# Attention and feed-forward block: products and sums of a key block in one run, and the sums of later values carried by GpSimd

## The chip, the cores and the metric

The kernel runs on one core of one Trainium2 chip. The metric is the device time of one execution in microseconds (us). Five engines work side by side, each through its own list of instructions, and wait for each other on semaphores: TensorE (PE in the rows; PEld is its weight load), VectorE (DVE), ScalarE (ACT), GpSimd (POOL) and SyncE (SP), which issues most of the transfers.

## The reference

One transformer layer over four sequences of 1024 tokens and 512 features: a modulated layer norm, attention with 16 heads of 32 features, a gated residual, then a second modulated norm and a gated feed-forward network with 4-bit weights. What matters here is the attention:

```python
scores = jnp.einsum('bthd,bshd->bhts', q, k)
mask = jnp.tril(jnp.ones((T, T), dtype=scores.dtype))
scores = scores * mask
attn = jax.nn.softmax(scores / T ** 0.5, axis=-1)
out = jnp.einsum('bhts,bshd->bthd', attn, v).reshape(B, T, H * Dh)
```

The mask multiplies the scores. A later key has the score 0 and not minus infinity, so it takes part in the softmax with the weight exp(0 - max). The output of a query is thus the sum over its own and earlier keys of weight times value, plus exp(0 - max) times the sum of the values of all later keys. That sum for each key position is what the kernel calls `vbehind`.

## The kernel before

Three stages follow each other. The first normalises the tokens, projects queries, keys and values and decodes weights. The second is the attention, in which all of the change lies. The third is the output projection and the feed-forward network.

The attention has 16 steps `n`, one for each sequence and group of four heads. Before them runs a short step -1 that prepares the first. Queries lie in two halves of 512 (`HALF`); keys in eight tiles of 128 (`QT`, `SHORT` = 4 to a half). A step goes through 12 blocks (`NBLK`): four key tiles for the first half of the queries, then eight for the second. In a block, the following is done, always for four heads (`GH`):

- TensorE computes the transposed scores of a key tile and the half of the queries, one matmul a head (`transposed_scores`, line 1152), into one of three buffers `ps_st`.
- ScalarE takes the exponential of each into `probsT` (line 1301), one of three buffers of four heads.
- On the four blocks at the diagonal of each half GpSimd sets the probabilities of later keys to zero (`masked`, line 1084).
- TensorE, two blocks behind (`LAG`), multiplies values and probabilities into `ps_o` (line 1174) and ones and probabilities into `ps_sum` (line 1172), four matmuls of 32 array columns each, one a head, which run side by side; each is two passes in the trace. This is `products(at, sums)`.
- For the step after, TensorE also computes the scores with queries in rows (`row_scores`, line 174), 40 units a step, three or four a block, into three buffers `ps_r`; VectorE takes each unit's maximum (`maximum`, lines 187 and 190) and, twice a step, turns the maxima into the rows that are stacked under the queries (`row_maxima`, lines 204 and 206).

Six small results a step (`MISC`) go through the same three `ps_r` buffers: the maxima turned by TensorE and read by ScalarE (blocks 1 and 5), exp(0 - max) spread over the features (`weight`, blocks 2 and 8, lines 1189 and 1271, into `e0`), and the sums of the values behind each key (`behind`, blocks 9 and 10, line 1193). A `behind` matmul sums within a tile only; ScalarE adds the sum of all tiles behind, tile by tile, each waiting for the one before (line 1282).

GpSimd's `add_masked` (lines 1091 to 1094) then makes `total`, the count of later keys times their weight, and `rest`, their values times it. When the last product of a half is done, VectorE reads out: `attn` is `ps_o` plus `rest`, `total` is `ps_sum` plus `total` (lines 1327 and 1328). It inverts the sums by a reduction that transposes, a reciprocal of 16 columns and a transposition back (lines 1336 to 1340). GpSimd multiplies (line 1099), ScalarE and GpSimd split the result into two parts (lines 1290 and 1105), and SyncE stores them.

The order on each engine is that of the code. On TensorE a block reads: scores of head 0, a unit, scores of head 1, the products of two blocks before, a unit, scores of head 2, the sums, a unit, scores of head 3, the remaining unit if there are four, the small result if there is one. A unit waits until the result three places before it in the row of `ps_r` results has been read; scores wait for the exponential three before; the first products of a half wait until `ps_o` has been read out.

In step 15 there are no units and no next step; the first output projection and the norm behind it are placed between its blocks.

Of the kernel before, what the change touches and what calls it, by code (L numbers as in the profile page):

```python
# [5 lines left out]
ALU = mybir.AluOpType  # L6
# [8 lines left out]
P = 128  # L15
# [42 lines left out]
def adaln_block(nc, x_in, wq_in, wk_in, wv_in, wo_in, gu_packed, gu_scales, dn_packed, dn_scales, c_in, wmod_in, out):  # L58
# [33 lines left out]
    with ExitStack() as whole:  # L92
# [786 lines left out]
        with ExitStack() as ctx:  # L879
# [66 lines left out]
            vb_self = sem("vb_self")  # L946
# [7 lines left out]
            inv_self = sem("inv_self")  # L954
# [105 lines left out]
            def _(pool):  # L1060
# [48 lines left out]
                for n in range(-1, STEPS):  # L1109
                    for blk in range(NBLK):  # L1110
# [15 lines left out]
                        if n >= 0 and blk == 8:  # L1126
                            low_attention(n, 0)
                        if n < STEPS - 1 and blk == 11:
                            add_masked(n + 1, 0)
# [4 lines left out]
            def _(pe):  # L1134
# [82 lines left out]
                for n in range(-1, STEPS):  # L1217
                    for blk in range(NBLK):
# [20 lines left out]
                        if blk in MISC and (n >= 0 if blk < 3 else n < STEPS - 1):  # L1239
                            misc(n, MISC[blk])  # L1240
# [12 lines left out]
            def _(act):  # L1253
                def misc(n, key):
# [12 lines left out]
                    elif what == "weight":  # L1267
                        wait(act, rest_done, rest_no(n, 1 - half))
                        if n < 0:
                            act.wait_ge(ones_done, 2 * GH)  # L1270
                        ins = act.activation(e0[:], bank[:], ACT.Exp)
                    else:
                        wait(act, rest_done, rest_no(n, 1))
                        for t in range(SHORT - 1, -1, -1):
                            tile, r = half * SHORT + t, SHORT - 1 - t
                            if r:
                                act.wait_ge(vb_self, 2 * (SHORT - 1) * (n + 1) + (SHORT - 1) * (1 - half) + r)
                            elif half == 0:
                                act.wait_ge(misc_read, misc_no(n, ("behind", 1)) + 1)
                            elif n < 0:  # L1280
                                act.wait_ge(table_done, 3)
                            ins = act.activation(vbehind[:, tile * P:(tile + 1) * P], bank[:, t * P:(t + 1) * P], ACT.Identity,
                                                 bias=vbehind[:, (tile + 1) * P:(tile + 1) * P + 1])
                            if t:
                                ins.then_inc(vb_self, 1)
# [28 lines left out]
            def _(dve):  # L1314
# [7 lines left out]
                def read_out(n, half):  # L1322
# [5 lines left out]
                    dve.tensor_tensor(total[half][:], ps_sum[:], total[half][:], ALU.add).then_inc(o_read, 1)  # L1328

                def invert(n, half):  # L1330


                    own = Count(inv_self, 2 * (2 * n + half))
                    dve.wait_ge(o_read, 2 * (2 * n + half + 1))
                    wait(dve, inv_done, 2 * n + half)
                    own(dve.tensor_reduce(few[:], total[half][:].rearrange("p (c i) -> p c i", i=SQ), AX_X, ALU.max, apply_transpose=True))
                    dve.wait_ge(inv_self, own.upto())
                    own(dve.reciprocal(few[:], few[:]))
                    dve.wait_ge(inv_self, own.upto())
                    dve.transpose(total[half][:].rearrange("p (c i) -> p c i", i=SQ), few[:].unsqueeze(2).broadcast_to([P, HALF // SQ, SQ])).then_inc(inv_done, 1)  # L1340

# [23 lines left out]
                for n in range(-1, STEPS):  # L1365
                    for blk in range(NBLK):
                        if 0 <= n < STEPS - 1:
                            for u in UNITS_OF[blk]:
                                maximum(dve, result_bank(("rows", n + 1, u)), n + 1, u)
                            if blk == SHORT - 1:  # L1370
                                row_maxima(dve, n + 1, 0, (misc_done, misc_no(n, ("max", 1)) + 1))
                        if n >= 1 and blk == LAG - 1:
                            read_out(n - 1, 1)
                            invert(n - 1, 1)
# [6 lines left out]
                        if n >= 0 and blk == SHORT + LAG - 1:  # L1381
                            read_out(n, 0)
                            invert(n, 0)
# [8 lines left out]
                invert(STEPS - 1, 1)  # L1392
# [619 lines left out]
```

## Time and profile before

| | us |
|---|---|
| median of 3 runs (1907.8 to 1908.63) | 1907.89 |
| profiled execution, its own time | 1907.08 |
| span of the profiled execution | 1905.3 |

In the profiled execution TensorE is busy for 1781.6 us, VectorE for 1227.8, ScalarE for 900.4 and GpSimd for 797.2. The attention's steps run from 384.9 us to about 1143 us of the span. A busy time is the sum of an engine's instructions with overlaps counted once. A matmul's duration in the rows holds its way through the array, too, so that neighbouring matmuls overlap: what one costs in a dense run is the distance between its start and the next one's start, not its duration. An idle time stands in brackets at the end of a row with what ended it.

### The profile page before, as it was taken

The page shows a single profiled execution, that of the slowest core. Times are in us where ns is not written, and L with a number is a line of the kernel's source. Part 1 is how long each engine was busy: PE and PEld are TensorE (multiplying, and loading weights), DVE is VectorE, ACT ScalarE, POOL GpSimd, SP SyncE. Part 2 cuts the span into 40 slices and gives each one's busy share as a digit, 9 for nine tenths or more (in the row PEclk, how much of TensorE's full clock was granted, in tenths as well). Part 3 has the DMA queues.
Part 4 walks back from the last instruction along what each step waited for, and adds up shares of the span by engine and source line. Part 5 has one row for each costly group of instructions (what it writes and reads, how often), then busy time and mean ns, then how long its engine had stood idle before and what let it go on. Part 6 is the DMA issues. An engine that isn't in the chain of part 4 may idle for free. (4 is left out here: it accounts for less than half of the span.)

```text
span 1905.3 us, 30530 instructions
## 1 busy us (share of the span) xinstructions
PE 1781.6 (94%) x9562; PEld 1171.8 (62%) x9562; DVE 1227.8 (64%) x2664; ACT 900.4 (47%) x1742; POOL 797.2 (42%) x724
## 2 busy tenths in 40 slices
PE   7999999799999999999999977989898989899986
PEld 6787787544444444444444435867686868677765
DVE  6646678457777777777777643565656565666664
ACT  2222322255555555555555533444444444444553
POOL 3100000133333333333333324666565757575675
PEclk9989999889999999999999997999999999999998
DMA  7556645734444555444444225111111121202000
GB/s 274 199 184 219 224 170 195 217 82 116 116 116 120 122 121 122 113 114 113 115 110 109 69 64 138 34 62 34 63 34 62 33 66 29 72 22 72 1 23 23
DMA packets 156316, 198.83 MB, mean 104 GB/s; under 512 B 14194, under 2 KB 80754, under 8 KB 155646
## 3 DMA queue, kind: packets, MB, share of 16 engines
q1 hardware_dynamic: 155646, 196.48, 36.2%
q8 instruction: 65, 1.06, 0.2%
q14 instruction: 93, 0.76, 0.1%
q10 hardware_dynamic: 512, 0.53, 0.1%
HBM read 117.78 MB, written 78.66 MB: 103 GB/s over the span
## 5 line engine op out<-in xcount | busy, mean ns | idle before, releaser
L1301 ACT ACTIVATE probsT<-ps_st 128x512 f32<-128x512 f32 (+3 forms) x768 | 343.7, 491 | 303.1 <-PE ps_st L1152 261.7
L1695 PE MATMUL bank<-h_part,guT 128*128 128x512 f32 x1408 | 397.4, 405 | 43.4 <-ACT acc L1773 14.2
L1888 DVE SCALAR_TENSOR_TENSOR acc<-bank,gsc,acc 128x512 f32<-128x512 f32 x352 | 263.9, 750 | 213.4 <-ACT acc L1773 139.7
L1695 PEld LDWEIGHTS bank<-h_part,guT 128*128 128x128 f32 x1408 | 269.0, 194 | 119.2 <-DVE acc L1888 22.9
L187 DVE CUSTOM_DVE_ANT_0 ps_r<-ps_r,lower 128x128 f32<-128x128 f32 (+1 forms) x480 | 229.1, 511 | 141.8 <-PE ps_r L174 141.4
L1704 PE MATMUL ps_y<-dnT,act_part 128*128 128x512 f32 x1056 | 306.4, 404 | 13.5 <-POOL act_part L1623 8.3
L1630 POOL TENSOR_TENSOR acc<-acc,second 128x512 f32<-128x512 f32 x176 | 232.3, 1326 | 143.2 <-DVE acc L1888 140.3
L174 PE MATMUL ps_r<-kstack,qstack 96*128 96x512 f32 (+1 forms) x720 | 275.7, 411 | 0.0
L174 PEld LDWEIGHTS ps_r<-kstack,qstack 96*128 96x128 f32 x720 | 131.0, 190 | 230.9 <-issue 111.7
L1152 PE MATMUL ps_st<-qstack,kstack 98*128 98x512 f32 (+2 forms) x768 | 267.3, 365 | 5.1 <-DMA qstack<-cT 5.1
L1704 PEld LDWEIGHTS ps_y<-dnT,act_part 128*128 128x128 f32 x1056 | 201.9, 193 | 66.6 <-POOL act_part L1623 11.8
L1084 POOL TENSOR_SCALAR_AFFINE_SELECT probsT<-probsT 128x512 f32<-128x512 f32 x128 | 81.7, 639 | 341.8 <-ACT probsT L1301 341.8
L190 DVE TENSOR_REDUCE mx<-ps_r 128x1 f32<-128x512 f32 x240 | 155.5, 682 | 55.9 <-PE ps_r L174 55.8
L609 PE MATMUL ps_proj<-h_part,w_part 128*128 128x512 f32 x768 | 190.4, 400 | 1.0 <-DVE h_part L714 1.0
L1773 ACT ACTIVATE second<-bank,gsc 128x512 f32<-128x512 f32 x176 | 121.1, 688 | 119.2 <-PE bank L1695 115.2
L1174 PE MATMUL ps_o<-probsT,v_sb 128*32 128x512 f32 (+3 forms) x1536 | 163.6, 497 | 9.7 <-DVE attn L1327 8.8
L1773 ACT ACTIVATE acc<-bank,gsc 128x512 f32<-128x512 f32 x176 | 119.9, 681 | 111.4 <-PE bank L1695 109.5
L1152 PEld LDWEIGHTS ps_st<-qstack,kstack 98*128 98x128 f32 x768 | 145.2, 191 | 34.5 <-ACT probsT L1301 13.2
L609 PEld LDWEIGHTS ps_proj<-h_part,w_part 128*128 128x128 f32 x768 | 142.9, 189 | 36.3 <-DVE h_part L714 2.2
L1172 PE MATMUL ps_sum<-probsT,ones 128*32 128x512 f32 (+3 forms) x1536 | 163.6, 498 | 0.0
L1623 POOL TENSOR_TENSOR act_part<-acc,act_part 128x512 fp32r<-128x512 f32 x88 | 113.5, 1290 | 94.0 <-ACT act_part L1783 85.0
L1637 POOL TENSOR_TENSOR acc<-acc 128x512 f32<-128x512 f32 x88 | 115.4, 1312 | 14.2 <-POOL acc L1630 13.1
(155 smaller groups left out, 2010.1 us busy)
## 6 DMA issues: line engine op xcount, KB each, us to landing
qstack<-q_hi SPq DMA_DIRECT2D x64, 256.0 KB, 4.4
kstack<-k_hi SPq DMA_DIRECT2D x64, 256.0 KB, 5.4
xh<-in_L_attn_x_dram SPq DMA_DIRECT2D x32, 256.0 KB, 4.1
q_hi<-qk_out SPq DMA_DIRECT2D x32, 256.0 KB, 2.1
q_lo<-qk_out SPq DMA_DIRECT2D x32, 256.0 KB, 2.7
k_hi<-qk_out SPq DMA_DIRECT2D x32, 256.0 KB, 2.1
k_lo<-qk_out SPq DMA_DIRECT2D x32, 256.0 KB, 2.5
v_rows<-v_out SPq DMA_DIRECT2D x32, 256.0 KB, 2.0
```

The costliest lines, as they stand in the source:

```text
L174: ins = pe.matmul(bank[:, a * width:(a + 1) * width], qstack[m % 2][0:STACK_K, h, i * P:(i + 1) * P], kstack[m % 2][0:STACK_K, h, first:fi ...
L187: ins = dve.tensor_tensor_reduce(row, row, lower[:, HALF - valid:HALF], 1.0, 0.0 if i < QT - 1 else LOWEST, ALU.mult, ALU.max, accum_out=to)
L609: ins = pe.matmul(bank[:], w[:, c * P:(c + 1) * P], h, start=(z == 0), stop=(z == 3 * KC - 1))
L1152: pe.matmul(ps_st[u % RING][:, at:HALF], kstack[n % 2][0:ROWS, h, j * P:(j + 1) * P], qstack[n % 2][0:ROWS, h, half * HALF + at:(half + 1) ...
L1172: ins = pe.matmul(ps_sum[rows, cols:HALF], ones[:], probsT[blk % RING][:, h, cols:HALF], start=(j == 0), stop=last)
L1174: ins = pe.matmul(ps_o[rows, cols:HALF], v_sb[n % 2][:, j, rows], probsT[blk % RING][:, h, cols:HALF], start=(j == 0), stop=last)
L1301: act.activation(probsT[blk % RING][:, h, at:HALF], ps_st[u % RING][:, at:HALF], ACT.Exp).then_inc(exp_done, 1)
L1630: pool.tensor_tensor(acc[j % 3][:, w, :], acc[j % 3][:, w, :], second[j % 2][:, w, :], ALU.add).then_inc(summed, 1)
L1695: ins = pe.matmul(span.bank(unit)[:], guT[:, g, o:o + P], h_part[y][:, g, :], start=(y == 0), stop=(y == 1))
L1704: ins = pe.matmul(ps_y[a][:], act_part[x][:, j % 3, a * P:(a + 1) * P], dnT[y][:, j, :], start=(j == 0 and z == 0), stop=(j == IC - 1 and ...
L1773: act.activation(to[:, w, :], span.bank(unit)[:], ACT.Copy, scale=gsc[:, o:o + 1]).then_inc(act_freed, 1)
L1888: dve.scalar_tensor_tensor(out=a, in0=span.bank(unit)[:], scalar=gsc[:, o:o + 1], in1=a, op0=ALU.mult, op1=ALU.add).then_inc(dve_freed, 1)
```

## The change

On TensorE, a block now has all its scores and units first, then products and sums behind each other, then the small result. ScalarE copies the `behind` results whole, 512 columns at a time, and GpSimd adds the first column of the tile behind to each tile (`carry`), seven additions a step at blocks 9 and 10. On VectorE, the inversion is cut into three parts with semaphores of their own, and each part stands behind one of the next block's maxima (blocks 2 and 6); in step 15, which has no maxima, they stand together.

The core of the difference:

```diff
+                def carry(n, half):
+                    pool.wait_ge(misc_read, misc_no(n, ("behind", half)) + 1)
+                    for tile in range(half * SHORT + SHORT - 1, half * SHORT - 1, -1):
+                        done = (QT - 1) * (n + 1) + QT - 2 - tile
+                        if tile < QT - 1:
+                            wait(pool, carried, done)
+                            pool.tensor_tensor(vbehind[:, tile * P:(tile + 1) * P], vbehind[:, tile * P:(tile + 1) * P],
+                                               vbehind[:, (tile + 1) * P:(tile + 1) * P + 1].broadcast_to([P, P]), ALU.add).then_inc(carried, 1)
                 def add_masked(n, half):
+                    pool.wait_ge(carried, (QT - 1) * (n + 1))
...
                         if n >= 0:
-                            transposed_scores(n, blk, 0)
-                            next_unit()
-                            transposed_scores(n, blk, 1)
-                            products(NBLK * n + blk - LAG, sums=False)
-                            next_unit()
-                            transposed_scores(n, blk, 2)
-                            products(NBLK * n + blk - LAG, sums=True)
-                            next_unit()
-                            transposed_scores(n, blk, 3)
+                            for h in range(GH):
+                                transposed_scores(n, blk, h)
+                                if h < GH - 1:
+                                    next_unit()
                         while units:
                             next_unit()
+                        if n >= 0:
+                            products(NBLK * n + blk - LAG, sums=False)
+                            products(NBLK * n + blk - LAG, sums=True)
...
-                        for t in range(SHORT - 1, -1, -1):
...
-                            ins = act.activation(vbehind[:, tile * P:(tile + 1) * P], bank[:, t * P:(t + 1) * P], ACT.Identity,
-                                                 bias=vbehind[:, (tile + 1) * P:(tile + 1) * P + 1])
+                        ins = act.activation(vbehind[:, half * HALF:(half + 1) * HALF], bank[:], ACT.Copy)
...
-                            for u in UNITS_OF[blk]:
+                            for z, u in enumerate(UNITS_OF[blk]):
                                 maximum(dve, result_bank(("rows", n + 1, u)), n + 1, u)
+                                if z < 3 and blk == LAG and n >= 1:
+                                    finish_sums(n - 1, 1, z)
+                                if z < 3 and blk == SHORT + LAG:
+                                    finish_sums(n, 0, z)
...
                             read_out(n - 1, 1)
-                            invert(n - 1, 1)
+                            read_sums(n - 1, 1)
```

`finish_sums(n, half, z)` is `turn_sums` (the reduction) for z = 0, `invert` (the reciprocal) for 1 and `spread_inverses` (the transposition) for 2.

TensorE, block 8 of step 0, before. `ps_st` are transposed scores, `ps_r` units (from line 174) and the `weight` result (from line 1189), `ps_o` products, `ps_sum` sums:

```order
L1152 MATMUL ps_st<-qstack_49,kstack_50 128x512
L174 MATMUL ps_r<-kstack,qstack 128x512
L1152 MATMUL ps_st<-qstack_49,kstack_50 128x512
L1174 MATMUL ps_o<-probsT,v_sb 32x512 x4
L174 MATMUL ps_r<-kstack,qstack 128x512
L1152 MATMUL ps_st<-qstack_49,kstack_50 128x512
L1172 MATMUL ps_sum<-probsT,ones 32x512 x4
L174 MATMUL ps_r<-kstack,qstack 128x512
L1152 MATMUL ps_st<-qstack_49,kstack_50 128x512
L1189 MATMUL ps_r<-cT,pick_r 128x512
```

The same block now, whose lines have moved by 16:

```order
L1168 MATMUL ps_st<-qstack_49,kstack_50 128x512
L174 MATMUL ps_r<-kstack,qstack 128x512
L1168 MATMUL ps_st<-qstack_49,kstack_50 128x512
L174 MATMUL ps_r<-kstack,qstack 128x512
L1168 MATMUL ps_st<-qstack_49,kstack_50 128x512
L174 MATMUL ps_r<-kstack,qstack 128x512
L1168 MATMUL ps_st<-qstack_49,kstack_50 128x512
L1190 MATMUL ps_o<-probsT,v_sb 32x512 x4
L1188 MATMUL ps_sum<-probsT,ones 32x512 x4
L1205 MATMUL ps_r<-cT,pick_r 128x512
```

Products and sums stood between the second and third and between the third and fourth scores, each with wide matmuls on both sides. They now stand together behind the last unit, and the `weight` result follows them.

VectorE, the end of block 1 and the beginning of block 2 of step 1, before. Lines 187 are maxima (each with a row that reads the accumulator), 1327 and 1328 the read-out, 1336 to 1340 the inversion:

```order
L187 ISA ps_r,mx<-ps_r,lower 128x384
L187 ISA mx 128x1
L1327 TENSOR_TENSOR attn<-ps_o,rest 128x512
L1328 TENSOR_TENSOR total<-ps_sum,total 128x512
L1336 TENSOR_REDUCE few<-total 128x16
L1338 RECIPROCAL few<-few 128x16
L1340 STREAM_TRANSPOSE total<-few 128x512
L187 ISA ps_r,mx<-ps_r,lower 128x384
L187 ISA mx 128x1
```

The same place now; 1330 and 1351 are the read-out, 1337, 1342 and 1347 the parts of the inversion:

```order
L1330 TENSOR_TENSOR attn<-ps_o,rest 128x512
L1351 TENSOR_TENSOR total<-ps_sum,total 128x512
L187 ISA ps_r,mx<-ps_r,lower 128x384
L187 ISA mx 128x1
L1337 TENSOR_REDUCE few<-total 128x16
L187 ISA ps_r,mx<-ps_r,lower 128x384
L187 ISA mx 128x1
L1342 RECIPROCAL few<-few 128x16
L187 ISA ps_r,mx<-ps_r,lower 128x512
L187 ISA mx 128x1
L1347 STREAM_TRANSPOSE total<-few 128x512
L187 ISA ps_r,mx<-ps_r,lower 128x512
```

The first maximum of block 2 follows the read-out at once, and a part of the inversion stands behind each maximum of the block.

GpSimd, blocks 8 to 11 of step 0, before: line 1084 masks a diagonal block, 1105 splits the attention, 1091 to 1094 are `add_masked` for the next step:

```order
L1084 AFFINE_SELECT probsT<-probsT 128x4x128
L1105 TENSOR_TENSOR rest<-attn,total 128x512
L1084 AFFINE_SELECT probsT<-probsT 128x4x128 x3
L1091 TENSOR_SCALAR e<-e 128x512
L1093 TENSOR_TENSOR total<-e,count 128x512
L1094 TENSOR_TENSOR rest<-e,vbehind 128x512
```

The same blocks now, with the additions of `carry` at line 1095:

```order
L1085 AFFINE_SELECT probsT<-probsT 128x4x128
L1117 TENSOR_TENSOR rest<-attn,total 128x512
L1085 AFFINE_SELECT probsT<-probsT 128x4x128
L1095 TENSOR_TENSOR vbehind<-vbehind 128x128 x3
L1085 AFFINE_SELECT probsT<-probsT 128x4x128
L1095 TENSOR_TENSOR vbehind<-vbehind 128x128 x4
L1085 AFFINE_SELECT probsT<-probsT 128x4x128
L1103 TENSOR_SCALAR e<-e 128x512
L1105 TENSOR_TENSOR total<-e,count 128x512
L1106 TENSOR_TENSOR rest<-e,vbehind 128x512
```

The three masks of blocks 9, 10 and 11 now have three and four additions between them, ahead of `add_masked`.

## Rows read from the trace of the kernel before

**Rows 1.** The page, part 1: busy us (share), count.

```profile
PE 1781.6 (94%) x9562; PEld 1171.8 (62%) x9562; DVE 1227.8 (64%) x2664; ACT 900.4 (47%) x1742; POOL 797.2 (42%) x724
```

**Rows 2.** Busy time by stretches, 400 to 1050 us.

```profile
core 0: us, PE busy (x) PEld busy (x) DVE busy (x) ACT busy (x) POOL busy (x), PEclk, DMA share, GB/s
400.00:1050.00 650.00, 641.52 (x4400) 299.52 (x4395) 473.41 (x1330) 377.88 (x867) 242.08 (x252) 1.00 0.48 115
```

**Rows 3.** The waits of TensorE, 400 to 1050 us: total, times, longest.

```profile
PE ps_o L1174 <- DVE attn L1327: 8.5, 28, 0.3
```

**Rows 4.** The timeline, TensorE: block 0 of steps 0 and 15 begins.

```profile
start us, us, engine line op out<-in xcount [idle before <-releaser]
384.94 0.79 PE L1152 MATMUL ps_st<-qstack,kstack 98*128 98x512 f32 x1 [5.14 <-DMA qstack<-cT]
...
1081.83 0.62 PE L1152 MATMUL ps_st<-qstack,kstack 98*128 98x512 f32 x2
```

**Rows 5.** The timeline, TensorE, block 8 of step 7.

```profile
739.31 0.40 PE L1152 MATMUL ps_st<-qstack,kstack 98*128 98x512 f32 x1
739.55 0.40 PE L174 MATMUL ps_r<-kstack,qstack 96*128 96x512 f32 x1
739.78 0.39 PE L1152 MATMUL ps_st<-qstack,kstack 98*128 98x512 f32 x1
740.10 1.06 PE L1174 MATMUL ps_o<-probsT,v_sb 128*32 128x512 f32 x8
741.10 0.50 PE L174 MATMUL ps_r<-kstack,qstack 96*128 96x512 f32 x1
741.44 0.39 PE L1152 MATMUL ps_st<-qstack,kstack 98*128 98x512 f32 x1
741.76 1.06 PE L1172 MATMUL ps_sum<-probsT,ones 128*32 128x512 f32 x8
...
743.09 0.40 PE L1152 MATMUL ps_st<-qstack,kstack 98*128 98x512 f32 x1
743.42 0.49 PE L1189 MATMUL ps_r<-cT,pick_r 8*128 8x512 f32 x1
```

**Rows 6.** The timeline, TensorE: 256-column groups in the loop, and at its end.

```profile
724.82 0.64 PE L1174 MATMUL ps_o<-probsT,v_sb 128*32 128x256 f32 x8
725.39 0.50 PE L174 MATMUL ps_r<-kstack,qstack 96*128 96x512 f32 x1
...
1138.53 0.64 PE L1174 MATMUL ps_o<-probsT,v_sb 128*32 128x256 f32 x8
1138.99 0.61 PE L1172 MATMUL ps_sum<-probsT,ones 128*32 128x256 f32 x8
1139.42 0.40 PE L1174 MATMUL ps_o<-probsT,v_sb 128*32 128x128 f32 x8
```

**Rows 7.** The timeline: VectorE's read-out, then TensorE.

```profile
730.99 0.68 DVE L1327 TENSOR_TENSOR attn<-ps_o,rest 128x512 f32<-128x512 f32 x1
...
731.82 1.06 PE L1174 MATMUL ps_o<-probsT,v_sb 128*32 128x512 f32 x8 [0.34 <-DVE attn L1327]
```

**Rows 8.** Groups of instructions, VectorE, 400 to 1050 us.

```profile
L190 DVE TENSOR_REDUCE mx<-ps_r 128x1 f32<-128x512 f32 x224 | 145.1, 682 | 52.2 <-PE ps_r L174 52.2
```

**Rows 9.** The same view, ScalarE.

```profile
L1301 ACT ACTIVATE probsT<-ps_st 128x512 f32<-128x512 f32 x335 | 186.3, 597 | 120.0 <-PE ps_st L1152 100.2 <-issue 18.7
...
L1282 ACT ACTIVATE vbehind<-ps_r,vbehind 128x128 f32<-128x128 f32 x112 | 41.2, 368 | 18.7 <-PE ps_r L1193 16.0
```

**Rows 10.** The timeline, GpSimd and ScalarE, blocks 6 to 9; GpSimd in step 15.

```profile
734.12 1.29 POOL L1099 TENSOR_TENSOR attn<-attn,total 128x512 f32<-128x512 f32 x1 [7.67 <-DVE total L1340]
...
738.07 1.09 POOL L1094 TENSOR_TENSOR rest<-e,vbehind 128x512 f32<-128x512 f32 x1
...
744.02 0.59 ACT L1271 ACTIVATE e<-ps_r 128x512 f32<-128x512 f32 x1
...
1131.21 0.23 POOL L1116 TENSOR_SCALAR var_eps<-mv 128x4 f32<-128x4 f32 x1
```

More of the change, by code:

```diff
@@ L945, in adaln_block @@
             misc_read = sem("misc_read")
-            vb_self = sem("vb_self")
+            carried = sem("carried")
             st_done = sem("st_done")
@@ L953, in adaln_block @@
             o_read = sem("o_read")
-            inv_self = sem("inv_self")
+            few_done = sem("few_done")
+            few_inverted = sem("few_inverted")
             inv_done = sem("inv_done")
@@ L1127, in _ @@
                             low_attention(n, 0)
+                        if n < STEPS - 1 and blk == 9:
+                            carry(n, 1)
+                        if n < STEPS - 1 and blk == 10:
+                            carry(n, 0)
                         if n < STEPS - 1 and blk == 11:
@@ L1327, in read_out, with turn_sums, invert, spread_inverses @@
                     dve.tensor_tensor(attn[:, half, :], ps_o[:], rest[half][:], ALU.add).then_inc(o_read, 1)
-                    dve.tensor_tensor(total[half][:], ps_sum[:], total[half][:], ALU.add).then_inc(o_read, 1)
-                def invert(n, half):
-                    own = Count(inv_self, 2 * (2 * n + half))
+                def turn_sums(n, half):
                     dve.wait_ge(o_read, 2 * (2 * n + half + 1))
                     wait(dve, inv_done, 2 * n + half)
[L1336 to L1339, printed above, removed]
-                    dve.transpose(total[half][:].rearrange("p (c i) -> p c i", i=SQ), few[:].unsqueeze(2).broadcast_to([P, HALF // SQ, SQ])).then_inc(inv_done, 1)
+                    dve.tensor_reduce(few[:], total[half][:].rearrange("p (c i) -> p c i", i=SQ), AX_X, ALU.max, apply_transpose=True).then_inc(few_done, 1)
+                def invert(n, half):
+                    dve.wait_ge(few_done, 2 * n + half + 1)
+                    dve.reciprocal(few[:], few[:]).then_inc(few_inverted, 1)
+                def spread_inverses(n, half):
+                    dve.wait_ge(few_inverted, 2 * n + half + 1)
+                    dve.transpose(total[half][:].rearrange("p (c i) -> p c i", i=SQ), few[:].unsqueeze(2).broadcast_to([P, HALF // SQ, SQ])).then_inc(inv_done, 1)
+                def read_sums(n, half):
+                    dve.wait_ge(o_read, 2 * (2 * n + half) + 1)
+                    dve.tensor_tensor(total[half][:], ps_sum[:], total[half][:], ALU.add).then_inc(o_read, 1)
+                def finish_sums(n, half, z):
+                    if z == 0:
+                        turn_sums(n, half)
+                    elif z == 1:
+                        invert(n, half)
+                    else:
+                        spread_inverses(n, half)
                 def first_residual(a):
@@ L1373, in _ @@
                             read_out(n - 1, 1)
-                            invert(n - 1, 1)
+                            read_sums(n - 1, 1)
+                        if n == STEPS - 1 and blk == LAG:
+                            for z in range(3):
+                                finish_sums(n - 1, 1, z)
+                        if n == STEPS - 1 and blk == SHORT + LAG:
+                            for z in range(3):
+                                finish_sums(n, 0, z)
                         if n == STEPS - 1 and blk in FIRST_WO:
@@ L1382, in _ @@
                             read_out(n, 0)
-                            invert(n, 0)
+                            read_sums(n, 0)
                     if n < STEPS - 1:
@@ L1391, in _ @@
                 read_out(STEPS - 1, 1)
-                invert(STEPS - 1, 1)
+                read_sums(STEPS - 1, 1)
+                for z in range(3):
+                    finish_sums(STEPS - 1, 1, z)
         dnT.append(fsb("dnT1", [P, IC, D], F32R))
```

9 lines of the change are left out of this document (removed).

## The prediction

> **What bounds the kernel now.** The first view is the page: TensorE is busy 94% of the span [rows 1]. Whether that is a limit in the stretch that the change touches, the view of busy time by stretches tells: between 400 and 1050 us, the middle of the attention loop, TensorE is busy 641.5 of 650 us at a granted clock of 1.00 (the 2.4 GHz level); VectorE has 473 and ScalarE 378 [rows 2]. The view of waits, of TensorE alone, then names a single wait in that stretch: 28 times for 0.3 us, on VectorE's read-out of `ps_o`, 8.5 us in all [rows 3]. So TensorE has always something to issue, and a step, from one `ps_st` of block 0 to the next step's, takes (1081.83 - 384.94) / 15 = 46.46 us [rows 4]. What shortens a step must be read from the starts of TensorE's own instructions in the timeline.
>
> Call a scores matmul for the softmax T (line 1152), a unit of row scores U (174), four products O (1174), four sums S (1172). T and U use 128 array columns, O and S 32 columns four times side by side. In an ordinary block [rows 5]: T to U 0.24, U to T 0.23 (739.31, 739.55, 739.78), but T to O 0.32; O to the U behind it 1.00; that U to its T 0.34 instead of 0.23; then T to S 0.32 again, and behind S the same. Entering a group of 32-column matmuls thus costs 0.32 - 0.24 = 0.08, and the first wide matmul behind it 0.34 - 0.23 = 0.11 (its weight load is not hidden). A third part sits inside the 1.00. It shows where a group follows a group: at the very end of the stage O and S of 256 columns stand back to back and O takes 1138.99 - 1138.53 = 0.46, while in the loop O of 256 columns with a U behind it takes 725.39 - 724.82 = 0.57; the S there, with an O behind it, takes 1139.42 - 1138.99 = 0.43 [rows 6]. Leaving costs 0.11 to 0.14, I take 0.125.
>
> **The change, part by part.**
>
> *One run of O and S.* Each block enters and leaves the 32-column form once instead of twice: 0.08 + 0.11 + 0.125 = 0.315 us saved a block, 12 blocks: 3.8 us a step. The two weight matmuls of a step (line 1189, 8 rows) pay an entry too, 743.42 - 743.09 = 0.33 against 0.24 [rows 5]; behind S that entry coincides with the leaving: 2 x 0.1 = 0.2. Instructions are neither added nor dropped on TensorE.
>
> *The wait of rows 3.* O of blocks 2 and 6 waits for the read-out of the half before. Now the last S of that half stands at the end of the block before, and a whole burst of T and U (seven slots, about 7 x 0.235 = 1.6 us; 1.2 us where T has 256 columns and, by estimate, half a slot) stands between it and O. The read-out takes 0.68 [rows 7] and starts as S ends. It is covered, and 8.5 / 14 steps = 0.6 us a step goes.
>
> *What is late next.* T and U now come in a burst without products between. Three buffers hold U's results, so a fourth U waits for VectorE to read the first: it ends 0.40 after its start [rows 5], is read in 0.68 [rows 8] from a few hundredths later, and TensorE goes on about 0.15 after such a read (730.99 + 0.68 to 731.82, [rows 7]): 1.2 to 1.3 us. The fourth U comes six slots behind the first, 6 x 0.235 = 1.4: no wait where T has 512 columns. Where it has 256 its slots are about half as long (an estimate from 512), six slots make 1.05, and the wait is 0.2. Four blocks of a step (5, 7, 9, 11) have four units; 11 has short T's, 9 middling ones, and 7 follows the block in which VectorE now places reduction, reciprocal and transposition between the maxima, so that it starts late. I take 0.5 us a step; the ends are 0 and, if each of the 12 blocks waited 0.25, 3 us. The fourth T of a block needs ScalarE's exponential of the first: 0.40 + 0.60 [rows 9] + 0.15 = 1.15 against five slots or 1.2: covered, by little, in blocks with units.
>
> *VectorE.* The same instructions in another order: 473 / 650 x 46.46 = 33.8 us a step [rows 2] of what would be 42.5. Its pieces of the inverse no longer stand as a block before the maxima of blocks 2 and 6. Cost nothing beyond the 0.5 above; if that cover went, it would be by whole reads of 0.68.
>
> *ScalarE.* Eight additions of 0.37 [rows 9] become two copies of 128x512 out of PSUM, as the 0.59 of line 1271 [rows 10]: 1.8 us less, on an engine busy for 378 / 650 of the time; on no path, worth nothing.
>
> *GpSimd.* Seven 128x128 additions a step are new, and the trace has none. The nearest rows are 0.23 for 4 columns and 1.29 for a 512-column product [rows 10]. I take a quarter of the latter, 0.32, with about 0.08 of waiting: 2.8 us a step, beside 242 / 650 x 46.46 = 17.3. Queued behind them are the masks of blocks 10 and 11, which O needs only two blocks later, and `add_masked` of the next step's first half, whose result VectorE needs at block 5 and ScalarE's exponential of line 1271 at block 2. At 0.32 this is hidden. At 1.29 the seven would take 9.6 us and could hold ScalarE at block 2 for about 1 us a step. I take 0, ends 0 and 1.
>
> *Sum.* A step: -3.8 - 0.2 - 0.6 + 0.5 = -4.1 us. Fourteen steps (1 to 14): -57.4. Step 0 has products in only ten blocks and one of the two waits: -3.15 - 0.2 - 0.3 + 0.5 = -3.15. In step 15 there are no units: four T in a row let the fourth wait for ScalarE, 1.15 - 0.8 = about 0.4 against the 0.3 saved, so 0.1 lost in each of 12 blocks, +1.2. Nothing before 384 us or behind 1143 us changes. Total -57.4 - 3.15 + 1.2 = -59. The profiled execution took 1907.08 us (span 1905.3); the median of the three is 1907.89. 1907.1 - 59 = 1848.
>
> Own range: 0.28 to 0.34 a block and 0 to 1.0 of new waits a step, with the 0.8 of the other two terms, give 3.2 to 4.9 a step, over 15 steps 48 to 73 us: 1834 to 1859.
>
> **Rivals.**
>
> *The hand-over from O to S is not free* (6%). For it: S loads other weights into the same array rows while O streams. Against it: the 0.46 and 0.43 of rows 6. If O kept its 0.125 and S paid 0.11 for its first load, a block saved 0.08: 1.0 + 0.2 + 0.6 - 0.5 = 1.3 us a step, 19 us: 1888. The Trainium skill, TensorE: Matmul & The Clock Gate, "The mechanism" in Part 3, says that a weight load overlaps running matmuls only where it goes to another row group, which here it doesn't; by that rule this case would hold. The trace does not agree at the one place where it shows the two groups together.
>
> *VectorE sets the pace* (7%). Its work comes in bursts with idle time between; for it speaks 33.8 of 42.5 us, against it that every block keeps a run of 32-column matmuls, up to 1.9 us, in which it catches up. With the upper end of 3 us of waits a step: 4.1 - 2.5 = 1.6 us a step, 24 us: 1883.
>
> *Slower* (3%). The inverse of half 0 is now spread over the maxima of block 6 and ends later there. Behind it on GpSimd stand the scaling and `add_masked` (734.12 to 739.16, 5.0 us), and behind that ScalarE's exponential of line 1271 at block 8, today at 744.02, 4.9 us later [rows 10]; ScalarE would stand there with T's exponentials queued behind it, and TensorE after two more T's. The place is passed once a step. The blocks between become about 1 us shorter and the inverse 1.5 us later, so 2.4 us of the 4.9 are left; beyond that each us of delay costs one. From 2.4 + 4.1 = 6.5 us on the kernel is slower; at 8 us (VectorE two blocks behind) it is 1.5 x 15 = 22 us slower: 1930. Nothing in the trace comes near.
>
> **How the numbers follow.** Forecast 84%, the rivals 6, 7 and 3%. The range 1836 to 1864 holds four fifths: the forecast's own range but for its lowest us, and a little towards the rivals for waits that I did not see. A measurement of this kernel tells 0.2%, some 4 us, from no change. Faster by over 0.2%: 95%, from the forecast and the first two rivals, less 2% for both together; within 0.2%: 2%; slower: 3%.
>
> **What would show it.** On TensorE: O to S in 0.86 to 0.89 us for 512 columns, and a step of about 42.4 us. No wait of O on the read-out. The fourth U of blocks 7 and 11 waiting on VectorE for some tenths of a us, others not. GpSimd's additions at about 0.3 us and nobody waiting for them. If O to S takes 1.00 us, the first rival holds; if many U's wait on VectorE, the second; if line 1271 waits on GpSimd, the third. I would be wrong altogether if the granted clock of the stage left 1.00.

## The result, and the profile after

The changed kernel takes 1888.38 us (median of four runs, 1884.49 to 1892.31) against 1907.85 us of the kernel before in the runs beside it (1907.68 to 1908.63): a ratio of 0.9897, interval [0.9885, 0.9910]. It is faster by 19.5 us, where 59 us were forecast, and lies outside the forecast range of 1836 to 1864. The direction was right, the size a third of what was said. The profiled execution took 1888.92 us, its span is 1887.2.

In the page of the kernel after, part 1 answers to [rows 1]:

```profile
PE 1733.5 (92%) x9562; PEld 1201.1 (64%) x9562; DVE 1199.2 (64%) x2664; ACT 857.2 (45%) x1646; POOL 841.0 (45%) x836
```

TensorE's busy time fell by 48 us and the span only by 18, so TensorE now idles where it did not. The view of waits, TensorE alone, between 440 and 1000 us, shows where; it answers to [rows 3]:

```profile
engine line waited for: us in total, times, longest us
PE ps_st L1168 <- ACT probsT L1304: 31.0, 25, 1.6
```

The read-out is gone from the list, as forecast. In its place stands one that the forecast did not have: a T (a scores matmul; T, U, O and S as in the prediction) that waits for ScalarE's exponentials, 25 times for 1.24 us in the mean. Each step has two such places. The timeline of TensorE shows one of them, the burst of block 2 of a step, with the end of block 1 ahead of it:

```profile
708.83 0.60 PE L1201 MATMUL ps_r<-ident,nbias 128*8 128x128 f32 x4
709.18 0.36 PE L1168 MATMUL ps_st<-qstack,kstack 98*128 98x256 f32 x1
...
709.62 0.28 PE L1168 MATMUL ps_st<-qstack,kstack 98*128 98x256 f32 x1
...
709.97 0.28 PE L1168 MATMUL ps_st<-qstack,kstack 98*128 98x256 f32 x1
710.10 0.50 PE L174 MATMUL ps_r<-kstack,qstack 96*128 96x512 f32 x1
711.84 0.39 PE L1168 MATMUL ps_st<-qstack,kstack 98*128 98x256 f32 x1 [1.24 <-ACT probsT L1304]
712.16 1.07 PE L1190 MATMUL ps_o<-probsT,v_sb 128*32 128x512 f32 x8
```

Three T's go out at 709.18, 709.62 and 709.97; three buffers hold their scores; the fourth T stands until 711.84. ScalarE's timeline in the same stretch tells what it did meanwhile:

```profile
709.46 0.59 ACT L1274 ACTIVATE cT<-ps_r 8x512 fp32r<-8x512 f32 x1 [0.61 <-PE ps_r L1201]
710.08 1.22 ACTq L1278 DMA_DIRECT2D qstack<-cT  x2
711.41 1.24 ACT L1304 ACTIVATE probsT<-ps_st 128x256 f32<-128x256 f32 x4 [1.35 <-issue]
```

At the end of blocks 1 and 5 ScalarE copies the turned maxima out of PSUM (0.59 us) and then issues the two transfers that put them into `qstack`. The issue of the two holds its queue for 1.22 us (the row marked ACTq). Only then come the exponentials of blocks 2 and 6, the first of which frees the buffer that the fourth T needs. The kernel before has the same 1.20 us, in its ScalarE timeline:

```profile
716.57 0.59 ACT L1260 ACTIVATE cT<-ps_r 8x512 fp32r<-8x512 f32 x1
717.19 1.20 ACTq L1264 DMA_DIRECT2D qstack<-cT  x2
718.48 0.94 ACT L1301 ACTIVATE probsT<-ps_st 128x256 f32<-128x256 f32 x3 [1.33 <-issue]
```

and its waits of ScalarE, 400 to 1050 us, list it, 28 times, twice a step:

```profile
ACT probsT L1301 <- PE ps_st L1152: 213.4, 287, 1.2
ACT probsT L1301 <- issue: 37.4, 28, 1.4
```

Block 6 of the kernel after shows the same in ScalarE's timeline, though there the idle time is put down to TensorE, whose first T had ended at 723.56, 1.7 us before:

```profile
723.98 1.20 ACTq L1278 DMA_DIRECT2D qstack<-cT  x2
725.28 2.07 ACT L1304 ACTIVATE probsT<-ps_st 128x512 f32<-128x512 f32 x4 [1.33 <-PE ps_st L1168]
```

In the old order units, O and S stand between a block's T's, so TensorE had other work while ScalarE issued. In the new order the four T's of a block stand within some 1.3 us, O and S come behind the fourth, and it has none.

The lengths in us of four of the twelve blocks, each from its first `ps_st` to the next block's (medians of steps 1 to 13), and of the step, the sum of its twelve blocks:

| kernel | step | block 2 | block 6 | block 10 | block 11 |
|---|---|---|---|---|---|
| before | 46.46 | 4.49 | 4.51 | 4.44 | 3.45 |
| after | 44.68 | 5.22 | 5.13 | 4.29 | 3.30 |

The eight blocks not listed gain 0.28 to 0.43 each, 2.8 together, and blocks 10 and 11 gain 0.15 each; blocks 2 and 6 lose 0.73 and 0.62. Steps 0 to 14 together, from 386.65 to 1061.51, take 674.86 us instead of 696.89 [rows 4]: 22.0 less. They begin 1.7 later, and what lies behind them takes 2.2 more; that is the 18.1 of the span.

### The profile page after: what moved, and what is told of

Same layout as the page of the kernel before. It is cut to its first block and busy times, and to the rows that moved or that the text cites. A ratio compares the mean times of both kernels' runs of the same rounds, so it can differ in the third digit from the quotient of the medians.

```text
span 1887.2 us, 30577 instructions
## 1 busy us (share of the span) xinstructions
PE 1733.5 (92%) x9562; PEld 1201.1 (64%) x9562; DVE 1199.2 (64%) x2664; ACT 857.2 (45%) x1646; POOL 841.0 (45%) x836
## 3 DMA queue, kind: packets, MB, share of 16 engines
q8 instruction: 65, 1.06, 0.2%
## 5 line engine op out<-in xcount | busy, mean ns | idle before, releaser
L1304 ACT ACTIVATE probsT<-ps_st 128x512 f32<-128x512 f32 (+3 forms) x768 | 322.5, 494 | 193.8 <-PE ps_st L1168 167.7
L1168 PE MATMUL ps_st<-qstack,kstack 98*128 98x512 f32 (+2 forms) x768 | 288.8, 381 | 46.6 <-ACT probsT L1304 41.1
L187 DVE CUSTOM_DVE_ANT_0 ps_r<-ps_r,lower 128x128 f32<-128x128 f32 (+1 forms) x480 | 222.4, 518 | 141.4 <-PE ps_r L174 141.4
L174 PE MATMUL ps_r<-kstack,qstack 96*128 96x512 f32 (+1 forms) x720 | 243.0, 371 | 0.0
L174 PEld LDWEIGHTS ps_r<-kstack,qstack 96*128 96x128 f32 x720 | 138.2, 192 | 29.7 <-DVE mx L187 5.8
```

The source lines that it names most:

```text
L174: ins = pe.matmul(bank[:, a * width:(a + 1) * width], qstack[m % 2][0:STACK_K, h, i * P:(i + 1) * P], kstack[m % 2][0:STACK_K, h, first:fi ...
L187: ins = dve.tensor_tensor_reduce(row, row, lower[:, HALF - valid:HALF], 1.0, 0.0 if i < QT - 1 else LOWEST, ALU.mult, ALU.max, accum_out=to)
L1168: pe.matmul(ps_st[u % RING][:, at:HALF], kstack[n % 2][0:ROWS, h, j * P:(j + 1) * P], qstack[n % 2][0:ROWS, h, half * HALF + at:(half + 1) ...
L1304: act.activation(probsT[blk % RING][:, h, at:HALF], ps_st[u % RING][:, at:HALF], ACT.Exp).then_inc(exp_done, 1)
```

## The experiments

Theory A: the changed order works as forecast in every block but the two where ScalarE stands at its two issues; moved behind the exponentials, they cost nothing and the rest of the forecast gain appears. Theory B: the block itself gained less than was worked out (the hand-over from O to S, or VectorE's pace), and the waits for ScalarE only stand where another would. The medians of the kernel before beside these runs lay between 1907.85 and 1909.2 us.

**The issue moved.** The two transfers go out behind the exponentials of blocks 2 and 6:

```diff
                     act.activation(cT[:], bank[0:NPART * GH, :], ACT.Copy).then_inc(misc_read, 1)
-                    act.wait_ge(misc_read, misc_no(n, key) + 1)
-                    m = n if half else n + 1
-                    for z in range(NPART):
-                        act.dma_start(qstack[m % 2][MAX_ROW + z:MAX_ROW + z + 1, :, half * HALF:(half + 1) * HALF].bitcast(F32),
-                                      cT[z * GH:(z + 1) * GH, :].bitcast(F32)).then_inc(max_loaded[half], DMA)
...
+                        if n >= 0 and blk == 2:
+                            place_maxima(n, 1)
+                        if n < STEPS - 1 and blk == 6:
+                            place_maxima(n, 0)
```

(`place_maxima` holds the removed lines.)

> The changed kernel, but ScalarE issues the two transfers of the row maxima behind the exponentials of the following block (2 and 6), not ahead of them. Theory A (issuing them takes ScalarE about 1.2 us, which stands ahead of the first exponential of blocks 2 and 6 and so holds the fourth scores matmul by 1.24 and about 1.4 us): both waits go, blocks 2 and 6 fall from 5.2 and 5.1 us to 3.8 and 3.7, the step from 44.7 to about 42, the kernel to 1845 to 1852. Rival B (the burst of scores itself is paced by ScalarE's exponentials or by VectorE's read-out): the fourth scores matmul still waits, over 1880.

Measured: 1836.49 us (1833.53 to 1837.25), ratio 0.9621 [0.9603, 0.9639], faster than the expected range. The step is 41.79 us, block 2 3.77, block 6 3.69. The timelines of TensorE and of ScalarE at the same place:

```profile
687.20 0.28 PE L1168 MATMUL ps_st<-qstack,kstack 98*128 98x256 f32 x1
687.33 0.50 PE L174 MATMUL ps_r<-kstack,qstack 96*128 96x512 f32 x1
687.67 0.31 PE L1168 MATMUL ps_st<-qstack,kstack 98*128 98x256 f32 x1
687.91 1.06 PE L1190 MATMUL ps_o<-probsT,v_sb 128*32 128x512 f32 x8
```

```profile
686.69 0.59 ACT L1281 ACTIVATE cT<-ps_r 8x512 fp32r<-8x512 f32 x1 [0.61 <-PE ps_r L1201]
687.19 1.21 ACT L1308 ACTIVATE probsT<-ps_st 128x256 f32<-128x256 f32 x4
688.02 1.22 ACTq L1272 DMA_DIRECT2D qstack<-cT  x2
```

The fourth T follows the unit ahead of it by 0.34, and the issue of 1.22 us stands behind the exponentials, where nobody waits for it. The copy of 0.59 stays ahead of them, so it is the issue that held the fourth T. The view of busy time by stretches has TensorE busy in the whole of 440 to 1000 us, and its list of waits there is empty:

```profile
440.00:1000.00 560.00, 560.00 (x4209) 309.06 (x4208) 431.36 (x1275) 324.96 (x752) 268.50 (x332) 1.00 0.52 126
```

Theory A holds. What is more, the step is 4.67 us shorter than before, and the forecast's gains add to 3.8 + 0.2 + 0.6 = 4.6.

**The same kernel again,** to see how far one result carries.

> The changed kernel with the later issue once more, beside the one above: 1834 to 1839 as the first time.

Measured: 1836.52 us (1835.01 to 1838.20), ratio 0.9625 [0.9610, 0.9639], step 41.77. The two agree.

**One issue moved, the other left.** Only the transfers ahead of block 2 are moved; those ahead of block 6 stay.

```diff
-                        if n < STEPS - 1 and blk == 6:
-                            place_maxima(n, 0)
```

> The changed kernel with the later issue at block 2 alone; block 6 keeps it ahead of its exponentials. Theory A: block 2 at 3.8 us, block 6 at 5.1, the step at 43.2, about half of what the later issue brought: 1855 to 1865. If the two places were one cause (a delay that is passed on), nearly all of it or none.

Measured: 1859.78 us (1855.81 to 1860.65), ratio 0.9736 [0.9720, 0.9752]; the step 43.23, one single step 45.13. Block 2 is 3.78, as with both moved, block 6 5.13, as with none. Its waits of TensorE, 420 to 1000 us:

```profile
PE ps_st L1168 <- ACT probsT L1308: 15.9, 13, 1.5
```

Half the waits and half the gain: 44.68 - 43.23 = 1.45 for block 2, 43.23 - 41.78 = 1.45 for block 6. The two places are alike and independent.

**The issue doubled.** Each transfer is cut in two, so that ScalarE issues four for the same bytes (the counts that the engines wait for double with it):

```diff
+                            for at in range(0, HALF, HALF // 2):
+                                act.dma_start(qstack[m % 2][MAX_ROW + z:MAX_ROW + z + 1, :, half * HALF + at:half * HALF + at + HALF // 2].bitcast(F32),
+                                              cT[z * GH:(z + 1) * GH, at:at + HALF // 2].bitcast(F32)).then_inc(max_loaded[half], DMA)
```

> The changed kernel with each transfer of the row maxima cut in two, so that ScalarE issues four at blocks 1 and 5 instead of two. Theory A: ScalarE needs about 1.2 us more, in full on the path, twice a step: 15 x 2.4 = 36 us and perhaps more drops of the clock, 1920 to 1940. Rival B: no more than 2 us slower than the changed kernel, under 1892.

Measured: 1980.78 us (1977.58 to 1984.46), ratio 1.0375 [1.0356, 1.0393]: slower than the kernel before and than the 1920 to 1940 that were expected. Most steps take 50.3 to 52.0 us (step 2 48.8, step 0 54.7), blocks 2 and 6 mostly 7.4 to 8.1. ScalarE's timeline, then TensorE's, at the same place:

```profile
701.32 2.41 ACTq L1279 DMA_DIRECT2D qstack<-cT  x4
703.83 1.24 ACT L1305 ACTIVATE probsT<-ps_st 128x256 f32<-128x256 f32 x4 [2.55 <-issue]
```

```profile
704.27 0.39 PE L1168 MATMUL ps_st<-qstack,kstack 98*128 98x256 f32 x1 [2.43 <-ACT probsT L1305]
704.58 1.13 PE L1190 MATMUL ps_o<-probsT,v_sb 128*32 128x512 f32 x8
705.47 1.95 PE L1188 MATMUL ps_sum<-probsT,ones 128*32 128x512 f32 x8
```

Two more issues hold ScalarE 1.19 us longer and TensorE's wait grows by the same 1.19, from 1.24 to 2.43. So it is the count of issues that TensorE waits for, not the bytes. That alone would make a step 2.4 us longer. It grew by 5.7 to 7.3 in most steps: S, behind the wait, takes 1.95 instead of 1.04, as the granted clock fell. Over 440 to 1000 us it is 0.92, where the kernel after has 0.99:

```profile
440.00:1000.00 560.00, 506.06 (x3460) 263.66 (x3458) 353.65 (x1048) 269.12 (x620) 221.39 (x276) 0.92 0.44 106
```

**The late issue in the kernel before.** The same edit as the first, in the old order.

> The kernel before with the two transfers of the row maxima issued behind the exponentials of blocks 2 and 6. Theory A: there the issue (1.2 us) lay beside products and units on TensorE and held nothing, so no difference, 1905 to 1910. If part of the waits of before was the issue too, and not VectorE's read-out alone, it is up to 9 us faster.

Measured: 1906.91 us (1904.75 to 1909.08), ratio 0.9990 [0.9981, 1.0000]; step 46.46, blocks 2 and 6 as before. The late issue by itself is worth 0.1%, hardly clear of nothing; it is the new order that makes the early issue cost.

**The new order alone.** The kernel before with the new order of TensorE, nothing else of the change.

```diff
-                            transposed_scores(n, blk, 0)
+                            for h in range(GH):
+                                transposed_scores(n, blk, h)
+                                if h < GH - 1:
+                                    next_unit()
+                        while units:
                             next_unit()
-                            transposed_scores(n, blk, 1)
+                        if n >= 0:
                             products(NBLK * n + blk - LAG, sums=False)
-                            next_unit()
-                            transposed_scores(n, blk, 2)
                             products(NBLK * n + blk - LAG, sums=True)
-                            next_unit()
-                            transposed_scores(n, blk, 3)
-                        while units:
-                            next_unit()
```

> The kernel before with TensorE's new order alone: ScalarE still adds the value sums tile by tile (1.57 us at blocks 9 and 10) and VectorE inverts in one piece. Theory A, taken further (whatever ScalarE does between two blocks holds the fourth scores matmul): besides the waits of blocks 2 and 6 there are waits of about 0.8 us at blocks 10 and 11, together 25 us a kernel, so 1905 to 1915, no gain over before. Rival (the other two parts of the change are beside the point): as the changed kernel, 1885 to 1890.

Measured: 1914.25 us (1911.34 to 1918.48), ratio 1.0035 [1.0025, 1.0044]: slower than before. Step 46.48; blocks 2 and 6 5.23 and 5.13 as in the kernel after, and blocks 10 and 11 5.26 and 4.12 where the kernel after has 4.29 and 3.30. Its waits of TensorE, 420 to 1000 us:

```profile
PE ps_st L1152 <- ACT probsT L1299: 30.6, 25, 1.3
PE ps_r L174 <- ACT vbehind L1280: 21.5, 26, 0.8
```

The second line is new. ScalarE adds the value sums tile by tile at the end of blocks 9 and 10, in a chain of four (1.57 us in its timeline), and that chain is also the read of a unit buffer:

```profile
754.38 1.57 ACT L1280 ACTIVATE vbehind<-ps_r,vbehind 128x128 f32<-128x128 f32 x4 [2.56 <-PE ps_r L1193]
```

Units of the next burst wait for that buffer. The copy as a whole and GpSimd's carry are what takes this wait away. With both waits the step is as long as before; of the 7.3 us by which the profiled span is longer, 3.4 lie in step 15.

**The rest alone.** The kernel after with the old order of TensorE (the diff above, turned round).

> The changed kernel with TensorE's old order: value sums copied whole and carried by GpSimd, the inversion cut in three. Both theories: TensorE had no wait on ScalarE or GpSimd, only 0.6 us a step on VectorE's read-out, so within 3 us of before, 1904 to 1909.

Measured: 1906.42 us (1902.63 to 1908.11), ratio 0.9989 [0.9979, 0.9998]; step 46.46. The wait on the read-out stays, as the row of 420 to 1000 us shows:

```profile
PE ps_o L1190 <- DVE attn L1332: 7.5, 25, 0.3
```

Neither half of the change gains more than about 0.1% by itself, and the new order alone loses 0.35%.

**What the moved additions are worth.** On the kernel with the late issue, the value sums go back to ScalarE, tile by tile, and GpSimd adds none:

```diff
-                        if n < STEPS - 1 and blk == 9:
-                            carry(n, 1)
-                        if n < STEPS - 1 and blk == 10:
-                            carry(n, 0)
...
-                        ins = act.activation(vbehind[:, half * HALF:(half + 1) * HALF], bank[:], ACT.Copy)
+                        for t in range(SHORT - 1, -1, -1):
...
+                            ins = act.activation(vbehind[:, tile * P:(tile + 1) * P], bank[:, t * P:(t + 1) * P], ACT.Identity,
+                                                 bias=vbehind[:, (tile + 1) * P:(tile + 1) * P + 1])
```

> The changed kernel with the later issue, but the sums of later values added on ScalarE tile by tile as before, none on GpSimd. Theory A (ScalarE's work between two blocks is on the path now): 1.0 us at block 10 and 0.8 at block 11, 27 us a kernel, 1860 to 1867. If only the issue mattered: 1834 to 1840.

Measured: 1865.66 us (1862.83 to 1866.82), ratio 0.9769 [0.9752, 0.9785]; step 43.60, blocks 10 and 11 5.26 and 4.12. The waits of TensorE, 420 to 1000 us:

```profile
PE ps_r L174 <- ACT vbehind L1295: 23.3, 28, 0.8
```

The move to GpSimd is worth 43.60 - 41.79 = 1.8 us a step, 29 us of the kernel. What waits is the unit, for its buffer, and no T in these blocks.

**What the cut inversion is worth.** On the same kernel, reduction, reciprocal and transposition stand in one piece behind the read-out again:

```diff
-                                if z < 3 and blk == LAG and n >= 1:
-                                    finish_sums(n - 1, 1, z)
-                                if z < 3 and blk == SHORT + LAG:
-                                    finish_sums(n, 0, z)
...
                             read_sums(n, 0)
+                            for z in range(3):
+                                finish_sums(n, 0, z)
```

(For the other half likewise, behind its own read-out.)

> The changed kernel with the later issue and VectorE's inversion in one piece behind the read-out. If cutting the inversion in three is worth something, units of blocks 2, 3, 6 and 7 wait for VectorE, up to 1 us a step, 1845 to 1852. If the run of products hides it: 1834 to 1839, as with the cut.

Measured: 1851.02 us (1849.80 to 1853.35), ratio 0.9701 [0.9685, 0.9717]; step 42.72, blocks 2, 3 and 7 longer by 0.34, 0.26 and 0.33. The waits of TensorE, 420 to 1000 us:

```profile
PE ps_r L1205 <- DVE mx L187: 3.7, 14, 0.3
```

VectorE then does set the pace in some blocks, for 0.93 us a step, 14.5 us of the kernel. Of that the wait listed, in block 2, holds about 0.3 a step. The other 0.6 lies in blocks 3 and 7, in delays too short for that list, which holds no idle time under 0.15 us. In block 7 the fourth unit starts 0.44 behind the T ahead of it, just after VectorE has read the unit three places before (710.04 + 0.14); TensorE's and VectorE's timelines:

```profile
709.79 0.39 PE L1168 MATMUL ps_st<-qstack,kstack 98*128 98x512 f32 x1
710.23 0.50 PE L174 MATMUL ps_r<-kstack,qstack 96*128 96x512 f32 x1
```

```profile
710.04 0.14 DVE L187 DVE_READ_ACCUMULATOR2_ANT mx<- 128x1 f32 x1
```

With the cut inversion, in the first experiment's kernel, the same two are 0.24 apart:

```profile
704.01 0.40 PE L1168 MATMUL ps_st<-qstack,kstack 98*128 98x512 f32 x1
704.25 0.46 PE L174 MATMUL ps_r<-kstack,qstack 96*128 96x512 f32 x1
```

**The last step in the old order.** The first experiment's kernel, with T T O T S T in step 15, which has no units:

```diff
+                            if n == STEPS - 1:
+                                transposed_scores(n, blk, 0)
+                                transposed_scores(n, blk, 1)
+                                products(NBLK * n + blk - LAG, sums=False)
+                                transposed_scores(n, blk, 2)
+                                products(NBLK * n + blk - LAG, sums=True)
+                                transposed_scores(n, blk, 3)
...
-                        if n >= 0:
+                        if 0 <= n < STEPS - 1:
```

> The changed kernel with the later issue, and in step 15 alone TensorE's old order (products after the second scores, sums after the third). The prediction lost 1.2 us there because four scores in a row wait for ScalarE. If that is so: 1 to 2 us faster than with the later issue alone. If the loads of step 15 decide its length anyway: no difference beyond 1 us.

Measured: 1835.49 us (1833.17 to 1837.91), ratio 0.9619 [0.9604, 0.9634]. Step 15, up to the start of its last block, takes 50.73 us, against 50.03 and 48.78 in the two runs of the first experiment's kernel and 50.75 in the kernel before. The totals overlap: inconclusive, and any effect is below what this can tell.

## Why the prediction was wrong

*What bounds the kernel:* right. TensorE sets the step; with its waits gone it is busy in 560 of 560 us. The sign against it, a granted clock off 1.00, showed a little: 0.99 over 440 to 1000 us, all of it from step 5 (last section).

*One run of O and S, 3.8 + 0.2 us a step:* the mechanism held. Ordinary blocks of the kernel after read, in TensorE's timeline:

```profile
730.34 1.06 PE L1190 MATMUL ps_o<-probsT,v_sb 128*32 128x512 f32 x8
731.23 1.04 PE L1188 MATMUL ps_sum<-probsT,ones 128*32 128x512 f32 x8
732.20 0.50 PE L1168 MATMUL ps_st<-qstack,kstack 98*128 98x512 f32 x1
```

O to S is 0.89, where O to a unit was 1.00 [rows 5], and the leaving is paid once, 0.97 from S to T. With the wait on the read-out (0.6) these terms make 4.6 us; without the waits for ScalarE the step loses 4.67. The sum agrees better than its parts: less the other two terms, a block saves 0.28 to 0.43 us in nine of the twelve, 0.52 in block 6 and only 0.15 in blocks 10 and 11. In 10 and 11 the third unit starts 0.04 us after ScalarE's copy of the value sums has freed its buffer, so it waits a little there; the rest of the spread was not taken apart.

*The wait of rows 3, 0.6 us a step:* right, it is gone with the changed order (and stays in the old one).

*What is late next:* this is the step that failed, in its last sentence, "The fourth T of a block needs ScalarE's exponential of the first: 0.40 + 0.60 [rows 9] + 0.15 = 1.15 against five slots or 1.2: covered, by little, in blocks with units." It assumes that ScalarE is free when the first T ends. In blocks 2 and 6 it is not: 0.59 us of a copy and 1.22 of an issue stand ahead. TensorE then idles ahead of the fourth T, 1.21 to 1.24 us in block 2 and 1.20 to 1.23 in block 6 of most steps, where the forecast had none. Against the same kernel without these waits the blocks are longer by 5.22 - 3.77 = 1.45 and 5.13 - 3.69 = 1.44, over 15 steps 43 us; step 5 lost another 3.4 (below). Together this is the 47 us by which the 674.86 of steps 0 to 14 exceed the 627.89 of the kernel with the late issue; step 15 adds some 4 (below), and the medians differ by 52. I had read TensorE's waits alone; the waits of ScalarE named the issue 28 times, at 1.4 us at most, in the kernel before, and the first line of [rows 9] ends in "issue 18.7". The other half of that paragraph, units waiting for VectorE at 0.5 us a step, hardly came: no such wait is in the list, and of the shorter ones the fourth unit of block 11 shows one, starting 0.04 us after VectorE's maximum. The 0.5 us a step make some 7 of the 12 us by which the kernel with the late issue is faster than the forecast of 1848.

*VectorE, cost nothing:* right for the change, but only because it cuts the inversion; whole, it costs 0.93 us a step.

*ScalarE, "on no path, worth nothing":* wrong as to its place. In the old order it holds; in the new order the additions on ScalarE would lengthen a step by 1.8 us. The error did not enter the sum, as the change removes them.

*GpSimd, 0.32 an addition, hidden:* 0.40 by the group of 84 below, and hidden. TensorE never waits on it, and ScalarE's line 1285 waits for TensorE, not for GpSimd (the group from 440 to 1000 us, the waits of ScalarE from 400 to 1020):

```profile
L1095 POOL TENSOR_TENSOR vbehind<-vbehind 128x128 f32<-128x128 f32 x84 | 33.6, 400 | 64.3 <-ACT vbehind L1288 59.6
```

```profile
ACT e L1285 <- PE ps_r L1205: 48.8, 27, 3.4
ACT probsT L1304 <- issue: 19.4, 14, 1.8
```

*Step 15, 0.1 lost a block:* the fourth T waits there, 0.22 to 0.24 in nine of the blocks instead of the forecast 0.4. In block 2 it waits 2.06, as the issue stands ahead there too, and that block ran at a granted clock of 0.70: 11.23 us, where the kernel before takes 6.64 and the one with the late issue 6.69. Up to the start of its last block step 15 took 54.18 us after, 50.75 before and 50.03 with the late issue. What the order itself is worth there the runs with and without it do not tell.

*The rivals.* The first, a hand-over from O to S that is not free, gave 1888 and the measured time is 1888.38. The number agrees by chance and the mechanism does not: O to S is 0.89 and the loss sits in two blocks of twelve. The Trainium skill, TensorE: Matmul & The Clock Gate, "The mechanism" in Part 3, by which a weight load overlaps only with work on another row group, would leave O to S at 1.00; the trace differs here, with 0.89, and the measurement decides. The second, VectorE as the pace, is not seen: in the list of its waits TensorE waits for ScalarE alone. The slower one did not occur, by the row of line 1285 above.

A rule that points to the failed step is in the Trainium skill, Trainium Kernel Development and Optimization, "Key Constraints": issuing transfers from several engines saves only the sequencer's issue time. This trace shows that time, 0.61 us a transfer on ScalarE's queue, and that work queued behind it waits.

## What to carry to other kernels

When a burst of one engine is to lean on another, read the other's own waits and the transfers it issues, block by block, not the busy share: here 45% busy hid 1.2 us at two places in a step. A wait that costs nothing can be the cover of an order that the change removes. A part may be worth nothing alone and much with the others: here the new order alone loses 0.35% and the rest alone gains 0.1%, both together gain 1%, and with the two issues moved behind the urgent work 3.8%.

## What was not expected of the hardware

The issue of a transfer from ScalarE's queue took 0.61 us (two 1.22, four of half the bytes 2.41), and the next exponential came behind it.

TensorE's granted clock fell behind some of its waits. In step 5 of the kernel after a T waited 1.63 us, and O and S behind it took 1.41 and 1.96 instead of 1.06 and 1.04; TensorE's timeline, then the stretches (the last figure but two is the granted clock, 0.50 being the 1.2 GHz level):

```profile
619.23 0.38 PE L1168 MATMUL ps_st<-qstack,kstack 98*128 98x256 f32 x1 [1.63 <-ACT probsT L1304]
619.54 1.41 PE L1190 MATMUL ps_o<-probsT,v_sb 128*32 128x512 f32 x8
620.70 1.96 PE L1188 MATMUL ps_sum<-probsT,ones 128*32 128x512 f32 x8
```

```profile
617.00:619.00 2.00, 0.60 (x3) 0.19 (x1) 2.00 (x7) 0.25 (x2) 0.00 (x0) 1.00 1.13 240
619.00:621.00 2.00, 1.77 (x13) 0.69 (x17) 1.45 (x6) 1.03 (x4) 0.90 (x2) 0.79 0.30 76
621.00:623.00 2.00, 2.00 (x9) 0.28 (x1) 0.00 (x0) 0.00 (x0) 0.98 (x1) 0.50 0.00 0
```

That step took 48.22 us instead of 44.78 as its neighbour: 3.4 more, for a wait only 0.4 longer than usual. Where waits of about 2.4 us and more stood, with four issues, the block with the wait was 7.4 to 9.0 us long in 29 of 30 cases, where 6.4 would be the wait alone. None of the waits of 1.15 to 1.24 us in the kernel after made its block longer so; of two waits of 1.49 us ahead of block 6's fourth T, where the block usually takes 5.13, one did (7.04, in the run with one issue moved) and one did not (5.42, in the kernel after). So a wait of TensorE can cost more than it lasts. The clock covers what the waits leave of the steps with four issues: one of 50.4 us has a mean granted clock of 0.93 and one of 51.9 us 0.90, and the shares missing, 50.4 x 0.07 = 3.5 and 51.9 x 0.10 = 5.2 us, are about what these two grew beyond the 2.4 of the waits (an estimate).
